# Filling the second left-over list of a two-layer graph kernel between its node stage and its last edge stage

**Trace summary.** The page is one execution under the profiler, slowest core; times in us unless marked ns, Lnnn a source line. Parts: engine busy times, 40 slices in busy tenths (PEclk is TensorE's granted clock), DMA queues, the critical chain, the costliest instruction groups (busy, mean ns, idle before and its releaser), DMA issues.

```text
span 2890.2 us, 63710 instructions
## 1 busy us (share of the span) xinstructions
PE 2557.0 (88%) x17687; PEld 1368.9 (47%) x17687; DVE 1826.9 (63%) x4147; ACT 1212.7 (42%) x3246; POOL 1821.9 (63%) x1878
## 2 busy tenths in 40 slices
PE   7965249999999888888887799999999999999998
PEld 3432024444444444444445655555555555555554
DVE  5742000012233446667787199999999999999996
ACT  3432036666666666666665422222222222222222
POOL 1011257777777777777771177777777777777773
PEclk9988669898899999899999899999999999999999
DMA  8788348898999999999996488787788777887785
GB/s 277 224 158 114 53 125 237 232 249 241 258 253 260 265 264 270 274 277 286 276 290 208 148 222 213 210 212 213 213 213 213 211 210 212 213 213 211 214 211 121
DMA packets 334183, 633.24 MB, mean 219 GB/s; under 512 B 100307, under 2 KB 155076, under 8 KB 334022
## 3 DMA queue, kind: packets, MB, share of 16 engines
q0 software_dynamic: 156944, 467.05, 59.7%
q1 hardware_dynamic: 110566, 123.63, 16.7%
q10 hardware_dynamic: 66640, 42.18, 4.7%
HBM read 486.98 MB, written 145.68 MB: 219 GB/s over the span
## 4 chain that ended last, share of the span: by engine, by line
PE 61%; DMA 12%; issue 8%; DVE 6%; POOL 6%; ACT 4%; ACTq 2%; POOLq 1%; DVEq 0%; SPq 0%
PE psum L1519 13%; PE psum L1540 9%; PE psum L1493 7%; PE psum L1552 7%; PE psum L1530 7%; PE psum L1390 5%; PE psum L1376 4%; DMA left_d<-id,pos 4%; PE psum L1347 4%; PE psum L1364 3%; DMA rows_alone<-table,src_idx 2%; POOL rows_alone L607 2%; POOL work L607 2%; PE psum L1438 1%; DMA work<-in_x 1%
## 5 line engine op out<-in xcount | busy, mean ns | idle before, releaser
L607 POOL DMA_INDIRECT work<-table,src_idx x784 | 782.0, 997 | 284.6 <-issue 226.7
L607 POOL DMA_INDIRECT rows_alone<-table,src_idx x784 | 772.9, 986 | 289.7 <-issue 224.1
L1519 PE MATMUL psum<-late,big 64*128 64x512 f32 x1568 | 392.3, 617 | 0.1
L1390 PE MATMUL psum<-net 128*128 128x256 f32 (+1 forms) x1176 | 372.9, 440 | 1.7 <-ACT net L778 1.0
L1234 DVE TENSOR_TENSOR big<-psum,rows_alone 128x768 f32<-128x768 f32 x392 | 370.7, 946 | 0.0
L1234 DVE TENSOR_TENSOR big<-psum,work 128x768 f32<-128x768 f32 x392 | 370.5, 945 | 0.0
L1168 DVE TENSOR_SCALAR deg<-late 128x1 f32<-128x1 f32 x49 | 7.4, 150 | 529.1 <-DMA late<-acc 529.1
L1540 PE MATMUL psum<-big 128*32 128x256 f32 x4704 | 289.7, 379 | 0.0
L1390 PEld LDWEIGHTS psum<-net 128*128 128x128 f32 (+1 forms) x1176 | 202.0, 198 | 124.0 <-issue 106.8
L742 ACT ACTIVATE apart<-iota_n,away_t 128x32 f32<-128x32 f32 x784 | 187.5, 310 | 138.1 <-POOLq L222 78.6
L1540 PEld LDWEIGHTS psum<-big 128*32 128x32 f32 x4704 | 152.9, 110 | 184.6 <-issue 117.3
(11 more groups left out here) (217 smaller groups left out, 3521.8 us busy)
## 6 DMA issues: line engine op xcount, KB each, us to landing
acc<-work POOLq DMA_DIRECT2D x98, 256.5 KB
hidden<-net ACTq DMA_DIRECT2D x98, 256.0 KB
big<-hidden SPq DMA_DIRECT2D x196, 128.0 KB, 3.2
out<-big POOLq DMA_DIRECT2D x98, 256.0 KB
acc<-late SPq DMA_DIRECT2D x50, 256.5 KB, 5.7
out<-late SPq DMA_DIRECT2D x50, 256.0 KB, 9.7
late<-acc SPq DMA_DIRECT2D x49, 256.5 KB
work<-in_x SPq DMA_DIRECT2D x49, 256.0 KB, 4.3
```

What stands on the lines that cost most here:

```text
L607: nc.gpsimd.indirect_dma_start(rows[s][:, j * D:(j + 1) * D], None, table, bass.IndirectOffsetOnAxis(ap=src_idx[s][:, j:j + 1], axis=0)).t ...
L1390: nc.tensor.matmul(psum[:, 5 + n, 0:HALF], w, h, start=True, stop=True).then_inc(net_layer[n], 1)
L1519: nc.tensor.matmul(psum[:, 2 * i2 + a, :], h3_in[part, s, i2 * P:(i2 + 1) * P], w4_sb[part, :], start=True, stop=True).then_inc(x_.weights, 1)
```

**Old kernel.**

- median of 3 runs: 2895.81 us (2884.55 to 2903.88)
- profiled execution: 2891.7 us, span 2890.2 us
- PE busy: 2557.0 us (88%)
- DVE, ACT, POOL busy: 1826.9, 1212.7, 1821.9 us
- granted TensorE clock, mean: 0.934
- moved by DMA: 633.24 MB, mean 219 GB/s

**Computes.**

```python
h = maximum(layernorm(x), 0)
agg = segment_sum(h[src], dst); deg = segment_sum(1, dst)
y = h @ W_self + b_self + (agg / maximum(deg, 1)) @ W_neigh
y = prelu(layernorm(y) * gamma + beta, alpha) + h
x = x + y
h = maximum(layernorm(x), 0)
x0, x1 = h[:, :128] @ W_up0, h[:, 128:] by W_up1            # per node, scaled
w = silu-MLP(edge_attr_8) @ W_mlp4                          # per edge, 4 x 128
m = w1*s0*y0, w2*s0*y1, w3*s1*y0, w4*<s1,y1>                # s = (x0, x1)[src], y = edge_attr_4
out = x + linear(segment_sum(m, dst)) / 10
```

**Change tried.**

- GpSimd fills only `left_b` before barrier 1. The places of `left_d` are stored to a DRAM tensor (`kept_d`); after the last add of stage B, GpSimd loads them back, makes the edge numbers again with an iota, fills `left_d` and loads its records, and then comes to barrier 2.
- Both scatters have a bound: `bounds_check=CAP - 1, oob_is_err=False`. Edges that aren't left over have places of CAP and above, which were written before.
- The totals and the lists are stored and loaded back by the SyncE queue at given tiles of stage A, where GpSimd did it; the metadata is stored at tile 3 and loaded at tile 5 (before: 7 and 9), the weights at tile 7 (before: 3), and the VectorE chores come about three tiles earlier. The loops that are written out tile by tile reach tile 33 on SyncE (before: 11) and 35 on VectorE (before: 37).
- In the node stage the bias add is one more link of VectorE's chain, waited for at once.

```diff
+    kept_d = nc.dram_tensor("kept_d", (P, NG * TJ), I32, kind="Internal").ap()
+        kept_pos, kept_ids = [v.bitcast(I32) for v in carve(
+            rows_alone[:, :, :].rearrange("p a b -> p (a b)"), [(NG * TJ,), (NG * TJ,)])]
...
                 if isinstance(n, int) and n == 3:
+                    store_meta()
+                if isinstance(n, int) and n == 5:
+                    load_meta()
+                if isinstance(n, int) and n == 7:
                     load_weights()
-                if isinstance(n, int) and n == 7:
-                    store_meta()
-                if isinstance(n, int) and n == 9:
-                    load_meta()
+                if isinstance(n, int) and n == 22:
+                    sp.wait_ge(s_totals, 1)
+                    sp.dma_start(totals, rank_last[:, :]).then_inc(s_lists_out, 16)
+                if isinstance(n, int) and n == 23:
+                    sp.wait_ge(s_lists_out, 16)
+                    sp.dma_start(tot_c, totals.rearrange("p c -> (p c)").partition_broadcast(P)).then_inc(s_totals_in, 16)
+                if isinstance(n, int) and n == 27:
+                    sp.wait_ge(s_need, 1)
+                    for at, width in ((0, 1), (1, 2), (3, 2)):
+                        sp.dma_start(lists[0, at * P:(at + width) * P].rearrange("(p c) -> p c", c=width),
+                                     need_i[:, at:at + width]).then_inc(s_lists_out, 16)
+                if isinstance(n, int) and n == 31:
+                    sp.wait_ge(s_pos, 1)
+                    sp.dma_start(kept_d, pos_d.bitcast(I32)).then_inc(s_kept, 16)
+                if isinstance(n, int) and n == 28:
+                    sp.wait_ge(s_lists_out, 4 * 16)
+                    sp.dma_start(meta_row[0:1, NEED:NEED + 5 * P], lists).then_inc(s_lists_in, 16)
...
-            rounds(sp, move_a, NT + 4, peel=11)
+            rounds(sp, move_a, NT + 4, peel=33)
...
+            sp.wait_ge(s_kept, 16)
             barrier(sp, 1)
...
-            for n, (left, pos, copied, filled) in enumerate(zip((left_b, left_d), (pos_b, pos_d), s_four, s_scattered)):
-                pos_i = pos.bitcast(I32)
+            def fill_list(n, left, pos_i, number, copied, filled):
...
                         for j in range(TJ):
                             nc.gpsimd.indirect_dma_start(
-                                left[j], bass.IndirectOffsetOnAxis(ap=pos_4[:, j:j + 1], axis=0), id_4[:, j:j + 1], None
-                            ).then_inc(filled, 16)
+                                left[j], bass.IndirectOffsetOnAxis(ap=pos_4[:, j:j + 1], axis=0), id_4[:, j:j + 1], None,
+                                bounds_check=CAP - 1, oob_is_err=False).then_inc(filled, 16)
                         pool.wait_ge(filled, (u + 1) * TJ * 16)
                         hold(pool)
+                pool.nop()
+
+            fill_list(0, left_b, pos_b.bitcast(I32), ids_i, s_four[0], s_scattered[0])
...
             load_records(bx, left_b, 0, rec_b, 1, 0)
-            load_records(dx, left_d, 0, rec_d, 1, 1)
...
-            pool.wait_ge(dx.rec_in, 16)
             barrier(pool, 1)
...
             pool.wait_ge(bm.added, NW * 16)
+            pool.dma_start(kept_pos, kept_d).then_inc(s_back, 16)
+            nc.gpsimd.iota(kept_ids, pattern=[[P, NG * TJ]], base=0, channel_multiplier=1).then_inc(s_ids, 1)
+            pool.wait_ge(s_ids, 2)
+            pool.wait_ge(s_back, 16)
+            fill_list(1, left_d, kept_pos, kept_ids, s_four[1], s_scattered[1])
+            load_records(dx, left_d, 0, rec_d, 1, 1)
+            pool.wait_ge(dx.rec_in, 16)
             barrier(pool, 2)
...
-            rounds(dve, a_step, NT + 1, peel=37)
+            rounds(dve, a_step, NT + 1, peel=35)
...
-                nc.vector.tensor_tensor(own, own, bias_bc[:, :], ALU.add).then_inc(c_biased, 1)
+                chain.link(nc.vector.tensor_tensor(own, own, bias_bc[:, :], ALU.add))
```

More of the change, by code:

```diff
@@ L97, in gnn_kernel @@
         bias_bc = sb("bias_bc", [P, D])
+        rows_alone = sb("rows_alone", [P, B_SLOTS - 2, TJ * D])
         net = sb("net", [P, 10 * HALF + 3 * P])
@@ L147, in gnn_kernel @@
         _, hT_b, stage_b, rows_in_work = carve(work, [(KC, D), (1, D), (2, AW), (2, TJ * D)])
-        rows_alone = sb("rows_alone", [P, B_SLOTS - 2, TJ * D])
         hn_t, res_t, dst_r, dst_c, start_c = carve(
@@ L206, in gnn_kernel @@
         s_need = sem("s_adds_needed")
-        s_lists_out = sem("s_lists_out")
         s_lists_in = sem("s_lists_in")
         s_totals = sem("s_leftover_totals")
-        s_totals_out = sem("s_leftover_totals_out")
+        s_lists_out = sem("s_totals_and_lists_out")
         s_totals_in = sem("s_leftover_totals_in")
         s_pos = sem("s_leftover_places")
+        s_kept = sem("s_places_kept")
+        s_back = sem("s_places_back")
         s_ids = sem("s_edge_numbers")
@@ L308, in gnn_kernel @@
         c_res_in = [sem(f"c_resid_in{s}") for s in range(2)]
-        c_biased, c_chain, c_h0, c_scale = sem("c_bias_added"), sem("c_vector_chain"), sem("c_h0_made"), sem("c_scale")
+        c_chain, c_h0, c_scale = sem("c_vector_chain"), sem("c_h0_made"), sem("c_scale")
         c_x2, c_h2 = sem("c_x2_made"), sem("c_h2_made")
@@ L510, in _ @@
                 pool.dma_start(whole[:, AW:], zero[:, 0:LIST_ROWS // P - AW].bitcast(I32)).then_inc(s_list_zero, 16)
[L512 to L522, removed]
             pool.wait_ge(s_lists_in, 16)
@@ L534, in _ @@
                         nc.gpsimd.tensor_copy(pos_4[:, :], pos_i[:, bass.ds(g * TJ, TJ)]).then_inc(copied, 1)
-                        nc.gpsimd.tensor_copy(id_4[:, :], ids_i[:, bass.ds(g * TJ, TJ)]).then_inc(copied, 1)
+                        nc.gpsimd.tensor_copy(id_4[:, :], number[:, bass.ds(g * TJ, TJ)]).then_inc(copied, 1)
                         pool.wait_ge(copied, (u + 1) * 2)
@@ L982, in chores @@
             def chores(n):
-                if n == 1:
+                if n == 0:
                     dve.wait_ge(s_dst, 16)
@@ L988, in chores @@
                                                        AX.X, ALU.min))
-                if n == 2:
                     setup.link(nc.vector.tensor_reduce(high[:, :].rearrange("p (u a) -> p a u", u=2),
@@ L992, in chores @@
                                                        AX.X, ALU.max))
-                if n == 3:
+                if n == 1:
                     setup.link(nc.vector.tensor_tensor(low[:, :], low_tile[:, 0:SIDES], low_tile[:, SIDES:], ALU.min))
@@ L1000, in chores @@
                                                        ALU.arith_shift_right))
-                if n == 4:
+                if n == 2:
                     flags(1, low_tile[:, :].rearrange(by_tile, u=2))
-                if n == 5:
                     flags(2, low[:, :].unsqueeze(1).to_broadcast([GP, 2, SIDES]))
                     dve.sem_inc(s_meta_made, 1)
-                if n == 10:
+                if n == 7:
                     dve.wait_ge(s_dst_cols, 16)
@@ L1011, in chores @@
                         start_bc[:, :].unsqueeze(2).to_broadcast([P, NG, TJ]), ALU.subtract))
-                if n == 11:
+                if n == 8:
                     setup.link(nc.vector.tensor_tensor(away_t[:, :], tile_bc[:, :], dst_c_i[:, :], ALU.subtract))
-                if n == 12:
+                if n == 9:
                     kill_pads(rel)
                     kill_pads(away_t)
-                if n == 13:
+                if n == 10:
                     setup.link(nc.vector.tensor_scalar(far, away_t[:, :], -float(SIDE), None, ALU.is_le))
                     setup.link(nc.vector.scalar_tensor_tensor(far, rel[:, :], float(P), far, ALU.is_ge, ALU.max))
-                if n == 14:
+                if n == 11:
                     setup.link(nc.vector.scalar_tensor_tensor(far, rel[:, :], 0.0, far, ALU.is_ge, ALU.mult))
-                if n == 15:
+                if n == 12:
                     setup.link(nc.vector.tensor_tensor_scan(rank_e, far, far, 0.0, ALU.add, ALU.max))
-                if n == 16:
+                if n == 13:
                     setup.link(nc.vector.tensor_copy(rank_last[:, 0:1], rank_e[:, NG * TJ - 1:NG * TJ]))
                     setup.link(nc.vector.tensor_tensor(pos_b, far, rank_e, ALU.mult))
-                if n == 17:
+                if n == 14:
                     setup.link(nc.vector.tensor_scalar(far, rel[:, :], float(P), None, ALU.is_ge))
@@ L1032, in chores @@
                         side_bc.rearrange("p (w a) -> p w a", a=SIDES), ALU.subtract))
-                if n == 18:
+                if n == 15:
                     setup.link(nc.vector.tensor_tensor(
@@ L1036, in chores @@
                         side_c.rearrange("p (w a) -> p w a", a=SIDES).unsqueeze(2).to_broadcast(per_pair), ALU.add))
-                if n == 19:
[L1038 to L1043, removed]
+                if n == 16:
+                    setup.link(nc.vector.scalar_tensor_tensor(far, rel[:, :], float(SIDE), far, ALU.is_ge, ALU.max))
```

(32 more changed lines are left out.)

**After the run.** The kernel now needs 5.1% less time.

The changed kernel takes 2749.35 us (median of 4 runs, 2744.8 to 2752.39); the kernel before, on the same chip, 2899.85 us (2884.55 to 2907.4). The ratio is 0.9493, 95% interval 0.946 to 0.9526: 5.1% faster. The forecast was 2781 us, 2740 to 2835.

What follows compares the result with a forecast made beforehand. Barrier 1 was taken to be held by GpSimd's serial list filling, after a stage A slowed by the same scatters. 2896 us, less 120 at barrier 1, plus 5 for an overrun at barrier 2, gave 2781 us, range 2740 to 2835.

Steps and rivals of the forecast that it cites:

- The mechanism of barrier 1: Ahead of barrier 1: taking nine stage-D units and one load of records out brings the barrier about 120 us earlier.
- The tail at barrier 1: From 322 to 390 us only GpSimd works, filling the stage-D list serially; about 62 us of this goes.
- The term of stage A: From 170 to 322 us scatters slow stage A; without them 152 us become some 80 plus about 10, winning 60 us.
- The overrun at barrier 2: GpSimd's new work beside stage E, 8 + 76 + 14 = 98 us, just fits its 107.8 us gap; 5 us charged.
- The condition about the bound: Scatters beside stage E: if places beyond the bound send nothing, the flight should be near the record gather's 2.45 us.
- The way to the other side: Bound saves no traffic; nine units beside stage E take 234 us, barrier 2 slips about 150 us: 2926 us; slower, chance 0.03.
- The extra link: In the node stage, the one more link was to cost nothing visible.

**Why the prediction was right, and where its reasons were not.**

**The main cause.** The larger part of the gain comes because the scatters no longer write the dead edges, those that aren't left over, to 128 places that lie 4 bytes apart. With the bound added to the kernel before and nothing else, it took 2778.3 us against 2879.2 us: 101 us, where the whole change brought 134 us when it was timed again (2878.4 to 2744.8 us). The same came from keeping every dead write and setting the places 1 KB apart: 2776.9 us. With the dead places moved to the middle of the list but left 4 bytes apart, it took 2888.7 us, nothing gained. The close writes cost twice. The scatter's own flight was 8.2 us with nothing beside it, against 2.1. And other transfers slowed down: stage A moved 138 GB/s from 165 to 240 us in the kernel before and 239 GB/s with the bound, with the scatter units running in both.

**The time and the direction were right.** The forecast took 115 us off 2896 us. Measured were 150 us off 2900 us, and the range (2740 to 2835 us) holds 2749.35 us.

**The mechanism of barrier 1 was right for this kernel, but not the only one that does it.** The forecast said that taking the nine stage-D units out of there would bring barrier 1 about 120 us earlier, and used the bound only at the other end. Each half of the change clears stage A by itself. GpSimd's first gather after barrier 1 came at 392.6 us in the kernel before, at 256.2 us with the units moved but unbounded, at 279.6 us with the bound and the units left in place, and at 246.4 us with both. So the move, with the earlier chores that come with it, wins 136 of the 146 us there alone, and the bound alone 113. The forecast took the price of a unit beside stage A as given, where most of it was the close writes.

With the bound in place the move brings only what the units took after stage A's end: with the list put back ahead of barrier 1 in the changed kernel, barrier 1 came 28 us later and barrier 2 9 us sooner after stage B's last add, and the kernel took 2769.0 us against 2744.8 us, 24 us. The earlier chores and the SyncE transfers are what still differs between that kernel and the one with the bound alone (2778.3 us): about 9 us, of which 5 us (274.6 against 279.6 us) show at barrier 1.

**The tail at barrier 1 was sized right.** The forecast said that 62 us of serial list filling after stage A would go. In the trace GpSimd's first gather of stage B came 70.6 us after the stand-still began at 322 us, and 6.4 us after it (from 240 us) in the changed kernel: 64 us. With the bound alone and every unit in place that stretch was 40 us, so the bound saves about half of the tail too. The 14.3 us for a unit was the distance of one pair of landings; the last four landed 14.3, 15.5 and 14.4 us apart.

**The term of stage A was too small.** The forecast gave 60 us for stage A running free of the scatters, with 10 us charged against it for the one remaining unit and the new waits of SyncE. Stage A ended at 240 instead of 322 us, 82 us sooner. The granted TensorE clock was 1.00 from 165 to 240 us where it had been 0.84, and the new SyncE waits on small transfers were 2.6 and 5.2 us. Barrier 1 came 146 us earlier, forecast 120.

**The overrun at barrier 2 was right in sum, its terms less so.** The forecast had 8 us for reload and iota, 76 for nine units and 14 for the records, 98 us, and an overrun of 5 us. Measured were 7.8, 86.1 and 8.6 us, together 102.5 (1393.1 to 1495.6), and then 8.2 us for GpSimd's drain and the barrier itself. The units took 9.6 us each instead of 8.45. The gap of 107.8 us held the flight of stage B's last add as well, so less of it was free. The stretch from that add to stage D's first gather grew by 6.6 us; stage E's last store lands at about 1495 us too, and the fill with its drain now ends last.

**The condition about the bound held in its effect, but its wording isn't shown.** The forecast said "if places beyond the bound send nothing, the flight should be near 2.45 us", with no row for that condition; that it came true was in part luck. The flight was 2.1 to 5.4 us. But the trace counts 128 packets in a unit with the bound (640 in five units) as without it (384 in three), so it can't tell whether a skipped place sends nothing or sends something harmless. Nothing has to be left out for a short flight: with all dead writes sent 1 KB apart it was 2.1 us too.

**The way to the other side was the right worry, too dear, and waited for the wrong thing.** The forecast had unbounded units of 26 us beside stage E, a chain of 234 us that holds barrier 2 for 150 us, and 2926 us. With the bound taken away from the changed kernel the nine units took 17.7 us each, 159.5 in all, and the stretch to stage D's first gather was 190.5 us instead of 115.3. What ended last there was not the fill but stage E's own last store: beside the close writes the core moved 90 GB/s where it had moved 161, at a granted clock of 0.75 instead of 0.95, and single stores of 256 KB flew up to 16.8 us. Barrier 1 came 9.8 us later, and the kernel took 2822.8 us: still 2.0% faster than before. So all but the bound is worth 56 us where each unit is dear and 34 us where it is cheap (2778.3 to 2744.8), and the bound is worth 101 us put in first and 78 us put in last (2822.8 to 2744.8).

**The extra link cost nothing that shows.** Stages B and C took 3.1 us less, stage D 1.3 us more.

**What stays open.** Why close places are dear. The Trainium skill, "DMA: Bandwidth & Descriptors", section "Specifications", says that transfers under 512 B are done as read-modify-write. By size alone that makes the two sets of 4-byte writes equally dear, and the runs contradict it: 2.1 us and 242 GB/s at 1 KB apart, 7.3 us and 130 GB/s at 4 bytes apart. Read-modify-writes that meet in the same stretch of memory would fit both, but no run here shows it, nor how far apart places must lie; only 4 bytes and 1 KB were tried. Three chips were used. The kernel before was 0.7% faster on the second and third (2879 and 2878 against 2900 us), and the ratio of the change was 0.9493 on the first and 0.9532 on the third, with intervals that overlap. The 24 us of the move are a difference between the third and the second chip, known to some 11 us.

**What to carry to other kernels.**

If a scatter must put unwanted elements somewhere, look at how close together those places are, not only at their number: bound them away, or set them far apart. When other transfers run at half their pace beside a small scatter while the DMA share stays high, make the scatter cheap before moving it: moved but still dear, it slowed stage E in place of stage A and gave back 82 of the 136 us. A change that does both at once has to be taken apart, since the gain at the place that was emptied proves nothing about which of the two made it: here either would have.

**What the runs showed of the hardware that was not expected.**

- 4-byte writes from 128 lanes to places 4 bytes apart: flight 7.3 to 9.4 us alone, 14 to 20 us beside stage A, and the stage's transfers at 130 to 138 GB/s with a DMA share of 0.83 to 0.94. The same writes 1 KB apart: 2.1 us alone, 3.4 to 4.6 us beside the stage, and 242 GB/s at a share of 0.74. A high DMA share was no sign of data moved. Beside stage E the close writes brought 161 GB/s down to 90 and the granted TensorE clock from 0.95 to 0.75, at a share of 0.47 both times, so there the share showed nothing either.
- A bound on the scatter and spread places gave the same times within the intervals (2778.3 and 2776.9 us) and the same flight alone (2.1 us).
- GpSimd's own time per scatter was about 1 us in all kernels (1001 and 978 ns without the bound, 1023 and 1008 ns with it, each before and after the move), so the bound cost nothing at issue that shows.
